# A ring of four rounded z tiles, turned three tiles ahead and normalised five ahead, in a gated-attention and mixture-of-experts layer

**Profile.** The page is one execution under the profiler, slowest core; times in us unless marked ns, Lnnn a source line. Parts: engine busy times, 40 slices in busy tenths (PEclk is TensorE's granted clock), DMA queues, the critical chain, the costliest instruction groups (busy, mean ns, idle before and its releaser), DMA issues.

```text
span 260.0 us, 5665 instructions
## 1 busy us (share of the span) xinstructions
PE 253.0 (97%) x2044; PEld 247.5 (95%) x2044; DVE 195.0 (75%) x472; ACT 159.2 (61%) x335; POOL 121.8 (47%) x162
## 2 busy tenths in 40 slices
PE   7899999999999999999999999999999999999995
PEld 6799999999999999999999999999999989999995
DVE  0887597897986886887788588668586586887774
ACT  3564645897685585595674574555595465776541
POOL 1021020373583385377179157238587466554541
PEclk9999999999999999999999999999999999999999
DMA  6870600003021003003003000000041124343312
GB/s 174 282 306 10 152 4 0 24 10 83 10 42 43 10 17 66 13 1 84 10 0 83 10 3 0 3 10 1 3 110 44 24 58 120 110 117 105 105 42 81
DMA packets 29300, 15.40 MB, mean 59 GB/s; under 512 B 21893, under 2 KB 27608, under 8 KB 29016
## 3 DMA queue, kind: packets, MB, share of 16 engines
q1 hardware_dynamic: 28728, 15.04, 20.5%
q10 hardware_dynamic: 544, 0.00, 0.1%
HBM read 9.13 MB, written 5.24 MB: 55 GB/s over the span
## 4 chain that ended last, share of the span: by engine, by line
PE 76%; DVE 5%; POOL 5%; DMA 4%; ACT 4%; issue 3%; SPq 1%; ACTq 0%; POOLq 0%; DVEq 0%
PE S L567 13%; PE S L569 13%; PE S L568 13%; PE A L567 8%; PE A L569 8%; PE A L568 8%; POOL pT_lo L491 3%; DMA ctx_nat<-in_ctx 3%; DVE max_parts L1349 2%; DMA ctx_nat<-z_scratch 2%; ACT ctx_nat L1127 1%; PE B L852 1%; PE T L567 1%; PE T L569 1%; PE T L568 1%
## 5 line engine op out<-in xcount | busy, mean ns | idle before, releaser
L567 PE MATMUL S<-xnT_hi,KQ_hi 128*128 128x256 f32 (+1 forms) x208 | 59.0, 284 | 0.0
L569 PE MATMUL S<-xnT_hi,KQ_lo 128*128 128x256 f32 (+1 forms) x208 | 58.3, 280 | 0.0
L568 PE MATMUL S<-xnT_lo,KQ_hi 128*128 128x256 f32 (+1 forms) x208 | 58.1, 279 | 0.0
L567 PE MATMUL A<-VO_hi,pT_hi 128*128 128x258 f32 x192 | 55.4, 288 | 0.0
L569 PE MATMUL A<-VO_hi,pT_lo 128*128 128x258 f32 x192 | 54.4, 283 | 0.0
L491 POOL TENSOR_TENSOR pT_lo<-ctx_nat,pT_hi 128x512 fp32r<-128x512 f32 (+1 forms) x28 | 33.7, 1217 | 44.0 <-ACT pT_hi L1071 43.9
L568 PE MATMUL A<-VO_lo,pT_hi 128*128 128x258 f32 x192 | 54.3, 283 | 0.0
L491 POOL TENSOR_TENSOR pT_lo<-sT_odd,pT_hi 128x512 fp32r<-128x512 f32 (+1 forms) x28 | 33.8, 1220 | 30.7 <-ACT pT_hi L1071 30.7
L567 PEld LDWEIGHTS S<-xnT_hi,KQ_hi 128*128 128x128 f32 (+1 forms) x208 | 38.3, 184 | 0.6 <-issue 0.5
L568 PEld LDWEIGHTS S<-xnT_lo,KQ_hi 128*128 128x128 f32 (+1 forms) x208 | 38.3, 184 | 0.0
L569 PEld LDWEIGHTS S<-xnT_hi,KQ_lo 128*128 128x128 f32 (+1 forms) x208 | 38.2, 184 | 0.0
(11 more groups left out here) (206 smaller groups left out, 666.9 us busy)
## 6 DMA issues: line engine op xcount, KB each, us to landing
X<-in_x SPq DMA_DIRECT2D x2, 1024.0 KB, 10.6
z_scratch<-ctx_nat SPq DMA_DIRECT2D x14, 128.0 KB, 2.0
ctx_nat<-z_scratch SPq DMA_DIRECT2D x14, 128.0 KB, 2.2
out<-X SPq DMA_DIRECT2D x7, 256.0 KB, 2.4
x_scratch<-xn SPq DMA_DIRECT2D x10, 128.0 KB, 2.6
wq<-x_scratch SPq DMA_DIRECT2D x5, 256.0 KB, 2.7
ctx_nat<-in_ctx SPq DMA_DIRECT2D x2, 512.0 KB, 5.6
ctx_nat<-in_ctx SPq DMA_DIRECT2D x2, 256.0 KB, 3.8
```

The costliest lines, as they stand in the source:

```text
L567: pe.matmul(dst, lhs_hi, rhs_hi, start=first, stop=False)
L568: pe.matmul(dst, lhs_hi, rhs_lo, start=False, stop=False)
L569: return pe.matmul(dst, lhs_lo, rhs_hi, start=False, stop=last)
```

**Timings so far.**

- time, median of 3 runs: 261.63 us (261.24 to 262.62)
- the profiled execution: its time, its span: 261.86 us, 260.0 us
- TensorE matmul busy: 253.0 us, 97%
- TensorE weight load busy: 247.5 us, 95%
- VectorE busy: 195.0 us, 75%
- ScalarE busy: 159.2 us, 61%
- GpSimd busy: 121.8 us, 47%
- share of the chain that ended last: TensorE, VectorE, GpSimd, DMA, ScalarE: 76%, 5%, 5%, 4%, 4%

**Reference program.**

```python
h = _layernorm(x)
q, k, v = h @ Wq.T + bq, ctx @ Wk.T + bk, ctx @ Wv.T + bv
attn = softmax(q @ k.T / sqrt(256))
x = x + tanh(g_xattn) * ((h + attn @ v) @ Wo.T + bo)

z = _layernorm(x)
logits = z @ Wg.T + bg                       # 8 experts
top_gates, top_idx = top_k(logits, 2)        # softmax over the two
hid = gelu(einsum('nd,erd->enr', z, W1))     # 8 x 64 hidden features
out = sum over the two experts of top_gates * 2.0 * (hid @ W2.T)
x = x + tanh(g_ffn) * out
```

**Change tried.** Four things. The rounded z tiles (`zT_hi`, `zT_lo`) become a ring of four instead of two, so `zT_high(t)` waits for `up(t-4)` and not `up(t-2)`. The two tiles that TensorE transposes get a PSUM bank each. In the steady loop VectorE's `turn_z` moves from between `route(u)` and `spread_gates(u)`, where it turned tile u+2, to the end of the tile's work, where it turns tile u+3; ScalarE rounds tile u+2 ahead of `gelu(u)` where it was u+1, and normalises tile u+5 where it was u+4; GpSimd's `zT_low` moves ahead by one tile with it. The order of the first tiles is rewritten to match.

```diff
--- before.py
+++ after.py
@@ -148,7 +148,7 @@
 
         ctx_flat = ctx_nat[:].rearrange("p n d -> p (n d)")
         hid = ctx_flat[:, 0:2 * ER].rearrange("p (b e r) -> p b e r", b=2, e=E)
-        ZB = 4
+        ZB, ZT = 4, 4
         z_end = 2 * ER + ZB * D
         zb = ctx_flat[:, 2 * ER:z_end].rearrange("p (b d) -> p b d", b=ZB)
         z_blocks = ctx_flat[:, z_end:z_end + 2 * D].rearrange("p (t b j a) -> p t b a j", t=2, b=4, a=DC)
@@ -159,7 +159,7 @@
 
             flat, b = w[:].rearrange("p a k -> p (a k)"), 2 * ER
             return (flat[:, 0:b].rearrange("p (b a n) -> p b a n", b=2, a=ET),
-                    flat[:, b:b + 2 * D].rearrange("p (b a n) -> p b a n", b=2, a=DC))
+                    flat[:, b:b + ZT * D].rearrange("p (b a n) -> p b a n", b=ZT, a=DC))
 
         hT_hi, zT_hi = reuse(ctxT_hi)
         hT_lo, zT_lo = reuse(ctxT_lo)
@@ -267,7 +267,7 @@
 
         def z_bank(t):
 
-            return T[:, 0:D]
+            return (T, S[3])[t][:, 0:D]
 
         def hidden_bank(t):
 
@@ -314,7 +314,7 @@
 
         def zT_part(w, t):
 
-            return w[:, t % 2].rearrange("p a (i b) -> p b a i", b=4)
+            return w[:, t % ZT].rearrange("p a (i b) -> p b a i", b=4)
 
         def chunk_of_features(w, dc):
 
@@ -524,7 +524,6 @@
                     pT_low(g, i)
                     if i == 2 and g + 3 < GROUPS:
                         x_moments(g + 3)
-
             def gate_hidden(t):
                 par = t % 2
                 pool.wait_ge(s_gelu, t + 1)
@@ -540,21 +539,20 @@
                                    ).then_inc(s_zT_low, 1)
 
             gate_hidden(0)
-            z_moments(TILES - 6, TILES - 2, 2)
             zT_low(2)
             gate_hidden(1)
             zT_low(3)
+            z_moments(TILES - 6, TILES - 2, 2)
+            zT_low(4)
             gate_hidden(2)
-            zT_low(4)
             z_moments(TILES - 2, TILES, 3)
+            zT_low(5)
             gate_hidden(3)
             for t in range(4, TILES - 2):
-                zT_low(t + 1)
+                zT_low(t + 2)
                 gate_hidden(t)
 
             for t in range(TILES - 2, TILES):
-                if t + 1 < TILES:
-                    zT_low(t + 1)
                 pool.wait_ge(s_gelu, t + 1)
                 pool.wait_ge(s_eg, t + 1)
                 pool.tensor_tensor(*gated_half(t, 0), ALU.mult).then_inc(s_gated, 1)
@@ -815,7 +813,7 @@
                 if t == 0:
                     pe.wait_ge(s_resid, GROUPS)
                 else:
-                    pe.wait_ge(s_zT_lo, t)
+                    pe.wait_ge(s_copy, NP * GROUPS)
                 for dc in range(DC):
                     mm = pe.transpose(z_bank(t)[:, dc * P:(dc + 1) * P], chunk_of_features(zb[:, t, :], dc), ident[:])
                 mm.then_inc(s_zT, 1)
@@ -834,7 +832,7 @@
                     pe.wait_ge(s_gelu, t - 1)
                 for b in range(2):
                     for dc in range(DC):
-                        mm = three(S[2 * par + b][:, 0:UPW], zT_hi[:, par, dc, :], zT_lo[:, par, dc, :],
+                        mm = three(S[2 * par + b][:, 0:UPW], zT_hi[:, t % ZT, dc, :], zT_lo[:, t % ZT, dc, :],
                                    w1T_hi[:, dc, b, :], w1T_lo[:, dc, b, :], dc == 0, dc == DC - 1)
                 mm.then_inc(s_up, 1)
 
@@ -1130,7 +1128,8 @@
             def zT_high(t):
                 if t >= 2:
                     act.wait_ge(s_zturn, t - 1)
-                    act.wait_ge(s_up, t - 1)
+                    if t >= ZT:
+                        act.wait_ge(s_up, t - ZT + 1)
                     act.activation(zT_part(zT_hi, t), z_turned[:, t % 2], ACT.Copy).then_inc(s_zT_hi, 1)
                     return
                 act.wait_ge(s_zT, t + 1)
@@ -1169,19 +1168,19 @@
             exponentials(g, 0)
             exponentials(g, 1)
             pT_high(g, 0)
-            normalize_z(2)
             exponentials(g, 2)
             pT_high(g, 1)
-            normalize_z(3)
             zT_high(0)
+            normalize_z(2)
             exponentials(g, 3)
             pT_high(g, 2)
             zT_high(1)
+            normalize_z(3)
             exponentials(g, 4)
             pT_high(g, 3)
-            normalize_z(4)
             exponentials(g, 5)
             pT_high(g, 4)
+            normalize_z(4)
             exponentials(g, 6)
             pT_high(g, 5)
             pT_high(g, 6)
@@ -1221,29 +1220,32 @@
             gelu(1)
             gate_of_two(1)
             normalize_z(5)
+            zT_high(3)
             hT_high(0)
-            zT_high(3)
+            normalize_z(6)
+            zT_high(4)
             gelu(2)
             gate_of_two(2)
-            normalize_z(6)
-            zT_high(4)
+            normalize_z(7)
             hT_high(1)
+            zT_high(5)
             gelu(3)
             gate_of_two(3)
-            normalize_z(7)
+            normalize_z(8)
             hT_high(2)
+            zT_high(6)
             gelu(4)
             gate_of_two(4)
-            normalize_z(8)
-            zT_high(5)
+            normalize_z(9)
             hT_high(3)
 
             def step2(u):
-                zT_high(u + 1)
+                if u + 2 < TILES:
+                    zT_high(u + 2)
                 gelu(u)
                 gate_of_two(u)
-                if u + 4 < TILES:
-                    normalize_z(u + 4)
+                if u + 5 < TILES:
+                    normalize_z(u + 5)
                 hT_high(u - 1)
 
             for u in range(5, TILES - 1):
@@ -1448,7 +1450,6 @@
 
                 dve.wait_ge(s_zr[t % 2], 16 * (t // 2))
                 if t >= 4:
-                    dve.wait_ge(s_zT_hi, t - 1)
                     dve.wait_ge(s_zT_low, t - 3)
                 dve.transpose(z_turned[:, t % 2], z_blocks[:, t % 2]).then_inc(s_zturn, 1)
 
@@ -1500,8 +1501,8 @@
             less_max(g, 6)
             zT_low(1)
             attention_out(g - 1)
+            z_statistics(g - 1)
             turn_z(2)
-            z_statistics(g - 1)
 
             def route(t):
 
@@ -1561,8 +1562,8 @@
             route(0)
             route(1)
             spread_gates(0)
+            spread_gates(1)
             turn_z(3)
-            spread_gates(1)
             hT_low(0)
             turn_z(4)
             route(2)
@@ -1574,21 +1575,22 @@
             hT_low(1)
             finish(0)
             spread_gates(3)
+            turn_z(6)
             hT_low(2)
             route(4)
             finish(1)
             spread_gates(4)
-            turn_z(6)
             hT_low(3)
             finish(2)
+            turn_z(7)
 
             def step2(u):
                 route(u)
-                if u + 2 < TILES:
-                    turn_z(u + 2)
                 spread_gates(u)
                 hT_low(u - 1)
                 finish(u - 2)
+                if u + 3 < TILES:
+                    turn_z(u + 3)
 
             for u in range(5, TILES - 2):
                 step2(u)
```

**Predicted.** TensorE was taken to set the pace at 3.33 us a tile, except where a one-tile ring of 3.75 us binds for six tiles. Gain 1.2 and loss 1.4 gave about no change, 261.8 us, range 260.0 to 263.6.

**Effect.** The edit cost 0.72% of the run time.

The changed kernel takes 263.71 us (median of 6 runs, 263.48 to 263.75) against 261.66 us before: a ratio of 1.0072, with a 95% interval of 1.0055 to 1.0089. By the medians it is slower by 2.05 us; the ratio stands for 1.9 us. Its profiled execution took 263.73 us, with a span of 261.9 us against 260.0.

What follows compares the result with a forecast made beforehand.

Steps and rivals of the forecast that it cites:

- no change: Outcome for the whole kernel: gain 1.2, loss 1.4, so 261.8 us; within half a per cent was given chance 0.45.
- The ring: Steady loop, z rounding through GELU, hT_high, hT_low, finish and turn: 3.75 us a tile, 0.4 above TensorE's 3.33, u 5 to 10.
- The gain at the first tiles: TensorE between 210 and 220 us: blocks read a tile earlier end late z tiles, 1.2 us gained, all on the path.
- The loss in the steady tiles: Tiles u from 5 to 10: 2.4 us less about 0.3 and about 0.7, leaving 1.4 us lost.
- The gross cost: Six tiles in which ScalarE still normalises, each 0.4 us above TensorE's pace: 2.4 us lost before anything is set against it.
- late blocks: Same six tiles: about 0.7 us that they lose in the old kernel to late block reads, subtracted from the loss.
- slack: Same six tiles: about 0.3 us that the GELU chain has in hand, subtracted from the loss.
- The tiles without normalising: Tiles after u = 10, where ScalarE no longer normalises: 0.5 us falls away, so the ring no longer binds.
- the likeliest time: Whole kernel: 261.8 us predicted.
- the slower side of half a per cent: Whole kernel slower by more than half a per cent: chance 0.28.
- the slower way that the prediction named: Ring costs its full 3.83 us, 0.5 a tile over eight tiles, with part of the starting gain: 264.2 us.

**Why the change was forecast as no change and came out slower.**

The main cause is the ring of waits that the new order closes within one tile. ScalarE rounds z tile u+2 ahead of GELU u and needs the turn that VectorE now does last; the turn stands behind `finish` (the residual) and `hT_low` (the low part of the hidden tile), and those behind ScalarE's `hT_high` (its high part), which follows its GELU. The ring measured 3.71 us a tile where TensorE needs about 3.33, and from the GELU of tile 5 to that of tile 11 the changed kernel took 22.55 us, 2.05 more than before. In the changed kernel with GpSimd gating each tile ahead of the next low part, moving the rounding alone behind `hT_high` brought 262.59 us to 260.62 us, which is 0.4% under the kernel before. With the turn alone moved last in the old kernel, 261.57 became 264.69 us, and tiles took the same 3.71 us.

Point by point:

- The ring. It was forecast from rows of the old kernel at 3.75 us a tile, and it is 3.71: from GELU to `hT_high`, `hT_low`, `finish` and the turn, the members kept about the same lengths in the new order. That its members ScalarE and VectorE are busy for only 60% and 75% of the stretch from 220 to 230 us says nothing against it. The Trainium skill, in PSUM — Partial Sum Buffer, section "Engine vs sequencer instructions", says that ScalarE's and VectorE's queues are strict first-in, first-out. The trace agrees: in the kernel before, VectorE stood idle for 0.56 us until a block came at 209.12 us, and the routing behind the turn started only at 209.49, although its matmuls had ended at 207.25.
- The gain at the first tiles. This step failed. It was forecast at 1.2 us, all on the path, from blocks of z that would be read back in time for VectorE's turn, and 0.18 us was left at the GELU of tile 5. The turn that had waited 0.56 us for its block waits no more, and TensorE is 0.48 us earlier from the second z transpose on, which no longer waits for VectorE; the forecast had not counted that. But the forecast took over the new places of GpSimd's low parts of z without asking what they would run beside: they fell on VectorE's gate arithmetic and held a 0.21 us operation for 0.91 us and a 0.14 us one for 0.49 us. With GpSimd's order changed for those tiles alone, the kernel took 262.41 us, and the GELU of tile 5 came 1.07 us earlier. So the gain existed, and the hold took it. That it then comes to about the forecast 1.2 us is in part luck, since the 0.48 us is in it.
- The loss in the steady tiles. It was sized at 1.4 us net and is 2.05 in tiles 5 to 11 and 0.18 behind them, of which 0.2 came back at the end. The gross cost was about right: 22.55 us for six tiles against 6 x 3.33 is 2.6, where 2.4 had been reckoned; some 0.25 of it is the hold again, in the first of the six. Too much was set against it: 0.7 us for late blocks, where the old kernel lost 0.5 in these tiles (20.50 against 20.0), and 0.3 us for slack, of which little was seen. The tiles without normalising were taken to lie under TensorE's pace, as 0.5 us would fall away; they took 3.58 us. Some 0.1 of that is the same hold, since with the gating put first they took 3.43 to 3.47. The rest was overlooked: the ring has a second branch, from the tanh over VectorE's gate operations to `hT_low`, and without normalising that branch is the longer one.
- The outcome. Of the 1.9 us by which the likeliest time was too low, 1.0 is the missing gain at the first tiles and about 0.8 the netting of the steady tiles. The measured 263.71 us is 0.1 us above the upper end of the range, 263.6 (1.0072 times the 261.63 us before is 263.5, just below it), so the range held barely or not at all. It is on the slower side of half a per cent, which had been given a lower chance than no change. What came is nearest to the slower way that the prediction named, a ring at nearly its full length with only part of the first gain, put at 264.2 us; but the ring was full for some six tiles and not for eight.
- The further look-ahead is not what costs: the old kernel, which has none of it, ran into the same 3.71 us once its turn was moved last. What it gives by itself no run shows. With the changed kernel's turn put back between routing and gates (262.23 us), a turn still waited 1.23 us for its block and tiles ran between 3.29 and 4.08 us; with the turn last and the rounding behind `hT_high` (260.62 us) they ran at 3.40 us.

**What to carry to other kernels.**

When an operation moves in one engine's list, follow its result once round all engines and count how many tiles the circle spans: its length divided by that number is a floor for the tile, however idle each member looks. Follow every branch of the circle, as the longest one counts. A long ring can be opened by moving one consumer behind the other work of its tile, if what it makes is wanted only a tile later, as here with the rounding. When work moves on GpSimd, look at which VectorE operations it will then run beside.

**What the runs showed of the hardware.**

Small VectorE operations with two operands in SBUF were held to the end of GpSimd's low part of z running beside them: 0.91 instead of 0.21 us and 0.49 instead of 0.14 us. The residual and `hT_low`, with one operand in PSUM, were not: with GpSimd's order changed for the first tiles, a low part from 209.19 to 210.07 us ran beside both, and they kept their 0.47 and 0.68 us. The Trainium skill, in SBUF — State Buffer, sections "SBUF: two separate sides" and "Who interferes with whom", says that a VectorE instruction with two SBUF inputs contends with a GpSimd instruction that reads SBUF, and that whichever starts first gets the shared ports for the whole instruction while the other fully blocks. The trace agrees for the low parts of z. It differs for a small GpSimd operation with a long run: a power of 128 x 2 numbers did not hold VectorE, as rows of GpSimd and of VectorE after show:

```profile
208.78 0.73 POOL L510 TENSOR_TENSOR z_rstd<-z_ve,minus_half 128x2 f32<-128x2 f32 x1
```

```profile
209.00 0.14 DVE L1522 TENSOR_TENSOR top_diff<-top 128x1 f32<-128x1 f32 x1
```

The measurement decides: within those 0.73 us the gate difference took its usual 0.14. Why a power does not hold it was not tried.
